# Attention with low-rank weight preparation: work of TensorE regrouped on a six-step cycle

### What is the reference?

```python
def layer(x):
    x = x + attn(layernorm(x))           # x: (4, 4096, 1024), 16 heads of 64
    return x + ffn(layernorm(x))

def attn(x):
    q, k = rope(x @ Wq.T + bq), rope(x @ Wk.T + bk)
    v = x @ Wv.T + bv
    return softmax(q @ k.T / 8) @ v @ Wo.T + bo

def qlora_linear(x, q, scale, bias, la, lb):      # six of them, 1024 x 1024, rank 32
    w = (q / 7.5 - 1.0) * repeat(scale, 16, axis=1)
    return x @ w.T + bias + (x @ la.T) @ lb.T

def ffn(x):                                       # three blocks
    for b in range(3):
        y = gelu(layernorm(qlora_linear(x, ...)))
        x = qlora_linear(y, ...) + x
    return x
```

### Which lines change?

In pairs 0 to 6 a projection has five of its eight matmuls at step 0 and three at step 3 of a six-step cycle (before: three, three and two at steps 0, 2 and 4). Values and sums are issued at step 2 (two values, one sum) and at step 5 (four values, two sums), where before two values and one sum came at every odd step. The low-rank product is a 128-row matmul on a tile with zeros in 96 rows, reloaded for each of six layers, where it was a 32-row one; it is placed with the projections. The last pair gets a plan of its own with one slot in three steps, each output projection whole in its slot, 18 of them instead of 19. The x tiles of the last pair are loaded one in four steps over 64 steps, not one in two over 32, and two other loads there are issued later. The reciprocals on VectorE come two steps earlier, and two or three rotations and the store of the output move by some steps.

```diff
+GROUPS = {3 * g + 2: ((3 * g, 3 * g + 2) if g % 2 == 0 else (3 * g - 1, 3 * g + 3))
+          for g in range(10)}
+GROUPS[31] = (30, 32)
...
+    kinds = ["-S*L*LLLLLL", "LSLLOOLOOLO", "OSOLOOLOLOL", "OSOLOOLOOLO"]
...
             if big:
                 kind, arg = big.pop(0)
-                uses.append((s0 + 6 * b, 5, kind, arg))
+                row.append((s0 + 6 * b, 4, kind, arg))
             if b == 0:
                 if p > 0 or q > 0:
-                    uses.append((s0 + 5, 1, "SEL", 0))
+                    row.append((s0 + 3, 1, "SEL", 0))
+            elif b == 1:
+                row.append((s0 + 9, 1, SINGLE[q][0], 0))
             else:
-                uses.append((s0 + 5 + 6 * b, 3 if b == 4 else 1, SINGLE[q][b - 1], 0))
+                kind = SINGLE[q][b - 1]
+                row.insert(0, (s0 + 6 * b + (2 if kind[0] == "N" else 0), 1, kind, 0))
...
-                        r = 32 * (i % 4)
-                        t.wait_ge(lab_ld, 32 if i < 4 else 64)
+                        t.wait_ge(lab_ld, 32 * (i + 1))
                         t.wait_ge(aux_free, u - 1)
-                        t.matmul(xbank(u), lab[r:r + 32, c * 128:(c + 1) * 128],
-                                 lab[r:r + 32, 1024 + half * 512:1536 + half * 512],
-                                 start=True, stop=True, tile_position=(r, 0)
-                                 ).then_inc(aux_full, 1)
+                        t.matmul(xbank(u), lab[:, c * 128:(c + 1) * 128],
+                                 lab[:, 1024 + half * 512:1536 + half * 512],
+                                 start=True, stop=True).then_inc(aux_full, 1)
...
-                            if kt == 2:
-                                pv(j - 2)
-                                pv(j - 1)
-                            elif kt % 2 == 1 and kt > 1:
-                                pv(j - 1)
-                                pv(j)
...
+                            if kt in GROUPS:
+
+                                a, b = GROUPS[kt]
+                                for k in range(a, b):
+                                    values(j - kt + k)
+                                for k in range(a, b, 2):
+                                    sums(j - kt + k)
+                            for (s0, ns, kind, arg, u) in use_at(p, n):
+                                pq_uses(p, n, s0, kind, arg, u)
...
-                                cuts = (0, 3, 3, 6, 6, 8)
-                                m0, m1 = cuts[n - s0], cuts[n - s0 + 1]
+                            m0, m1 = (0, 5) if n == s0 else (5, 8)
...
                                     o_load(0)
+                                if n % 4 == 2 and n < 64:
+                                    x_load(n // 4)
+                                if n == 52:
                                     o_load(1)
+                                if n == 68:
                                     sy.wait_ge(w_st[0], 64)
                                     sy.wait_ge(w_st[1], 64)
                                     sy.dma_start(wl0[:], w_bf[0]).then_inc(wl_ld[0], 16)
-                                if 2 <= n < 32 and n % 2 == 0:
-                                    x_load(n // 2 - 1)
-                                if n == 33:
-                                    x_load(15)
...
+                    g_.memset(lab, 0.0).then_inc(lab_zero, 1)
+                    g_.wait_ge(lab_zero, 1)
+                    lab_load(0)
```

More of the change, by code:

```diff
@@ L24 @@
 NPB = 6
-SINGLE = [["L", "L", "L", "L"], ["NK0", "L", "L", "NK1"], ["L", "L", "NQ", "BT"], ["BB", "L", "L", "L"]]
-def plan_last():
[L35 to L40, removed]
-        uses.append((s0 + 5, 1, "SEL", 0))
[L42 to L48, removed]
+SINGLE = [["L", "L", "L", "L"], ["L", "NK0", "L", "NK1"], ["L", "L", "NQ", "BT"],
+          ["BB", "L", "L", "L"]]
+GROUPS = {3 * g + 2: ((3 * g, 3 * g + 2) if g % 2 == 0 else (3 * g - 1, 3 * g + 3))
+          for g in range(10)}
+GROUPS[31] = (30, 32)
+def plan_last():
+    kinds = ["-S*L*LLLLLL", "LSLLOOLOOLO", "OSOLOOLOLOL", "OSOLOOLOOLO"]
+    uses, bias = [], 0
+    for q in range(4):
+        for i, c in enumerate(kinds[q]):
+            if c == "*":
+                uses.append((32 * q + 3 * i, 1, "OB", bias))
+                bias += 1
+            elif c != "-":
+                uses.append((32 * q + 3 * i, 1, {"S": "SEL"}.get(c, c), 0))
     return uses
@@ L61, in plan_pair @@
         for b in range(5):
+            row = []
             if big:
                 kind, arg = big.pop(0)
-                uses.append((s0 + 6 * b, 5, kind, arg))
+                row.append((s0 + 6 * b, 4, kind, arg))
             if b == 0:
                 if p > 0 or q > 0:
-                    uses.append((s0 + 5, 1, "SEL", 0))
-            else:
-                uses.append((s0 + 5 + 6 * b, 3 if b == 4 else 1, SINGLE[q][b - 1], 0))
+                    row.append((s0 + 3, 1, "SEL", 0))
+            elif b == 1:
+                row.append((s0 + 9, 1, SINGLE[q][0], 0))
+            else:
+                kind = SINGLE[q][b - 1]
+                row.insert(0, (s0 + 6 * b + (2 if kind[0] == "N" else 0), 1, kind, 0))
+            uses += row
     return uses
@@ L190, in build_nc @@
         lab_ld = sem("lab_ld")
+        lab_zero = sem("lab_zero")
         q_ld = sems("q_ld", 2)
@@ L699, in use_at @@
                 def use_at(p, n):
[L701 to L704, removed]
+                    return [row for row in PLAN[p] if row[0] <= n < row[0] + row[1]]
                 def uses_ended(p, n):
@@ L1017, in scores, with values @@
                                  tile_position=(64, 0)).then_inc(s_done, 1)
-                    def pv(j):
+                    def values(j):
                         p, kt = j // 128, j % 32
@@ L1032, in pv, with sums @@
                                  start=(kt == 0), stop=(kt == 31), tile_position=(0, 64))
[L1033 to L1041, removed]
+                    def sums(j):
+                        kt = j % 32
+                        if kt == 0 and j > 0:
+                            t.wait_ge(d_ev, j // 32)
+                        a0, b0 = (j % NPB) * 1024, ((j + 1) % NPB) * 1024
+                        for i, c0 in enumerate((a0, a0 + 512, b0, b0 + 512)):
+                            ins = t.matmul(ps_d[32 * i:32 * i + 32, :], ones32,
+                                           pp[:, c0:c0 + 512], start=(kt == 0),
+                                           stop=(kt == 30), tile_position=(0, 32 * i))
+                        ins.then_inc(pd_done, 1)
                     def select(u):
@@ new lines, in pq_uses @@
+                    def pq_uses(p, n, s0, kind, arg, u):
+                        if kind == "O":
+                            out_mm(u, arg, 0, 8)
+                        elif kind == "OB":
+                            bias_mm(u, arg)
+                        elif kind == "SEL":
+                            select(u)
+                        elif kind == "L":
+                            lora(u, arg)
+                        elif kind in ("NK0", "NK1", "NQ"):
+                            t.wait_ge(sqq_done, 6 * p + 1 + {"NK0": 2, "NK1": 4, "NQ": 6}[kind])
+                            t.wait_ge(aux_free, u - 1)
+                            norm_mm(t, u)
+                        elif kind == "BT":
+                            t.wait_ge(mx_done, p + 2)
+                            t.wait_ge(aux_free, u - 1)
+                            bound_t(t, u)
+                        elif kind == "BB":
+                            t.wait_ge(pm_done, p + 2)
+                            t.wait_ge(aux_free, u - 1)
+                            bound_b(t, u)
+                        elif n in (s0, s0 + 3):
+                            m0, m1 = (0, 5) if n == s0 else (5, 8)
+                            if kind == "V":
+                                m0, m1 = 2 * m0, 2 * m1
+                            w = p // 2 + 1 if kind == "V" else p + 1
+                            if n == s0:
+                                t.wait_ge(aux_free, u - 1)
+                                if kind == "V":
+                                    t.wait_ge(wv_ld[w % 2], 16 * (w // 2 + 1))
+                                else:
+                                    t.wait_ge(wqk_ld[w % 2], 16 * (w // 2 + 1))
+                            for m in range(m0, m1):
+                                proj_mm(t, w, kind, arg, m, u, xbank(u))
@@ L1178, in p2_act @@
                             bound_bias(s, p + 1)
-                        if j in (896 + 64 + 20, 896 + 96 + 24):
+                        if j in (896 + 64 + 19, 896 + 96 + 28):
                             rstd2(s, 0 if j < 992 else 1)
@@ L1203, in dve_step @@
                         [row for row in PLAN[p - 1] if row[0] + row[1] == 128] if p > 0 else [])
-                ROPES = {(0, 18): ("K", 0, 0), (1, 2): ("K", 1, 1), (1, 12): ("K", 2, 2),
```

(57 more changed lines are left out.)

### Where does the old version spend its time?

The page is one execution under the profiler, slowest core; times in us unless marked ns, Lnnn a source line. Parts: engine busy times, 40 slices in busy tenths (PEclk is TensorE's granted clock), DMA queues, the critical chain, the costliest instruction groups (busy, mean ns, idle before and its releaser), DMA issues.

```text
span 1818.7 us, 32766 instructions; the slowest of 8 cores (1812.0 to 1818.7 us)
## 1 busy us (share of the span) xinstructions
PE 1656.2 (91%) x10754; PEld 617.7 (34%) x10754; DVE 942.4 (52%) x1447; ACT 1425.4 (78%) x1457; POOL 270.8 (15%) x221
## 2 busy tenths in 40 slices
PE   1667999999999999999999999886998899999889
PEld 1443233223223323323322322221223445445334
DVE  4553663653463465565355356434567843443763
ACT  4555999999999999999999999996875485685570
POOL 0010000000000000000000010003324406107720
PEclk9878999999999999999999999998999999999999
DMA  8425222221421321222132152178425010112313
GB/s 247 141 86 92 73 54 47 71 59 32 97 51 36 82 67 39 56 70 65 33 81 57 33 117 59 42 202 221 127 83 182 13 47 1 59 47 78 119 59 150
DMA packets 69583, 148.92 MB, mean 82 GB/s; under 512 B 8752, under 2 KB 28592, under 8 KB 68400
## 3 DMA queue, kind: packets, MB, share of 16 engines
q1 hardware_dynamic: 50544, 116.68, 20.2%
q0 software_dynamic: 18880, 30.16, 9.7%
HBM read 122.95 MB, written 33.03 MB: 86 GB/s over the span
## 4 chain that ended last, share of the span: by engine, by line
PE 74%; ACT 6%; issue 4%; DVE 3%; DMA 2%; DVEq 2%; ACTq 1%; SPq 0%
PE ps_m L1012 15%; PE ps_m L1028 13%; PE ps_m L898 9%; PE ps_x L283 9%; PE ps_m L1038 8%; PE ps_m L867 7%; ACT pp L1184 6%; PE ps_x L276 5%; PE ps_x L1078 3%; DMA prep<-sT_in 2%; PE ps_x L1091 2%; PE ps_x L773 1%; PE ps_m L881 1%; DVE vb L954 1%; DVE pp L971 1%
## 5 line engine op out<-in xcount | busy, mean ns | idle before, releaser
L1184 ACT ACTIVATE pp<-ps_m,biasM 128x1024 bf16<-128x1024 f32 x1024 | 1096.8, 1115 | 111.4 <-PE ps_m L1015 87.2
L1012 PE MATMUL ps_m<-qb,kb 64*128 64x512 bf16 x1024 | 394.5, 388 | 41.1 <-ACT pp L1184 37.0
L1015 PE MATMUL ps_m<-qb,kb 64*128 64x512 bf16 x1024 | 396.6, 390 | 0.0
L1028 PE MATMUL ps_m<-pp,vb 128*64 128x512 bf16 x1024 | 319.9, 394 | 5.0 <-DVE oraw L1216 4.8
L1030 PE MATMUL ps_m<-pp,vb 128*64 128x512 bf16 x1024 | 320.0, 394 | 0.0
L1511 POOL DMA_DIRECT2D prep<-qwT_in x96 | 51.2, 534 | 1097.1 <-DVE prep L1285 1093.6
L1012 PEld LDWEIGHTS ps_m<-qb,kb 64*128 64x128 bf16 x1024 | 94.2, 93 | 336.2 <-issue 335.3
L1038 PE MATMUL ps_m<-pp,mats 128*32 128x512 bf16 x2048 | 205.7, 392 | 0.0
L283 PE MATMUL ps_x<-XT,wqk 128*128 128x512 bf16 x712 | 202.7, 390 | 0.7 <-issue 0.6
L898 PE MATMUL ps_m<-prep,vb 128*128 128x512 bf16 x768 | 175.4, 387 | 0.2
L302 DVE TENSOR_SCALAR raw<-ps_x,cols 128x512 bf16<-128x512 f32 x89 | 66.7, 749 | 187.4 <-PE ps_x L283 187.4
(11 more groups left out here) (135 smaller groups left out, 1858.7 us busy)
## 6 DMA issues: line engine op xcount, KB each, us to landing
prep<-sT_in SPq DMA_DIRECT2D x96, 256.0 KB
xt<-x_in SPq DMA_DIRECT2D x32, 512.0 KB, 5.3
swb<-raw SPq DMA_DIRECT2D x192, 64.0 KB, 2.0
prep<-qwT_in POOLq DMA_DIRECT2D x96, 128.0 KB, 4.2
w_bf<-wout SPq DMA_DIRECT2D x48, 256.0 KB, 4.6
XT<-x_in SPq DMA_DIRECT2D x16, 512.0 KB, 11.1
x2scr<-XT SPq DMA_DIRECT2D x16, 512.0 KB, 2.7
wvb<-x2scr POOLq DMA_DIRECT2D x16, 512.0 KB, 3.6
```

The source lines that it names most:

```text
L1012: t.matmul(ps_s[:, o0:o0 + 512], kb[0:64, k0:k0 + 128], qb_[0:64, q0:q0 + 512], start=True, stop=True, tile_position=(0, 0))
L1015: t.matmul(ps_s[:, o0 + 512:o0 + 1024], kb[64:128, k0:k0 + 128], qb_[64:128, q0:q0 + 512], start=True, stop=True, tile_position=(64, 0)).t ...
L1028: t.matmul(ps_o[0:64, :], vb[:, v0:v0 + 64], pp[:, b0:b0 + 512], start=(kt == 0), stop=(kt == 31), tile_position=(0, 0))
L1184: s.activation(pp[:, (j % NPB) * 1024:(j % NPB) * 1024 + 1024], ps_s[:, (j % 2) * 1024:(j % 2) * 1024 + 1024], AF.Exp, bias=biasM[:, p % 2 ...
```

### How fast was the old version?

| what | value |
|---|---|
| median of 3 runs | 1820.4 us (1818.57 to 1824.58) |
| profiled execution | 1820.21 us, span 1818.7 us |
| TensorE busy | 1656.2 us, 91% |
| ScalarE busy | 1425.4 us, 78% |
| VectorE busy | 942.4 us, 52% |
| exps (L1184) | x1024, 1115 ns each, from 161.4 to 1373.7 us |
| idle of ScalarE before exps | 111.4 us, 87.2 of it until a scores matmul |
| TensorE busy, 560 to 720 us | 157.19 of 160.00 us |
| TensorE busy, 1160 to 1320 us | 133.41 of 160.00 us, granted clock 0.95 |
| L1285 waiting for sT_in, 1160 to 1380 us | 22.9 us in 5 waits |

### What did the forecast say?

TensorE was taken to set the pace in attention while projections run, with lumped steps stalling ScalarE through only two score tiles. Terms: 1820 + 27 + 6 - 18 + 2 = 1837 us; predicted 1836 us, range 1805 to 1858.

### What happened to the run time?

Run time went up by 1.5%.

The kernel after took 1845.95 and 1850.08 us; against the kernel before the ratio is 1.0149, 95% interval 1.0132 to 1.0166. The change makes the kernel 1.5% slower. (Executions in which one die had a lower granted clock and was longer, two of four here, are left out of every time in this document, which is why the median of all four, 1911.49 us, is not used.) The profiled execution took 1845.95 us, its slowest core 1844.4 us.

What follows compares the result with a forecast made beforehand.

Steps and rivals of the forecast that it cites:

- The direction: Whole kernel: slower by over 0.3% at chance 0.67; within 0.3% 0.12, faster by over 0.3% 0.21.
- the main mechanism: Attention pairs: lumped TensorE work in steps 5 and 0 overruns about 0.3 us of slack by some 1.1 us together.
- about five switches of 0.1 us go from each cycle: Six-step cycle on TensorE in attention: about five layout switches removed, work falling from 6.91 to about 6.3 us.
- Pairs 0 to 5, +27 us predicted: Attention pairs 0 to 5: cycle 7.17 to 7.38 us against 6.91, 1.1 us more per 32 steps, +27 us.
- Pair 6, +6 us predicted: Attention pair 6: the longer cycle adds 6 us.
- The last pair, -18 us predicted: Last attention pair: spread x loads recover most of about 19 us of stalls, output projections switch less, -18 us.
- Behind attention, +2 us predicted: Stretch behind attention: one output projection more, +2 us.

### Why was the prediction right?

The prediction was 1836 us, slower, in a range of 1805 to 1858. The measured time is 1846 to 1850 us, 1.5% above before. The direction, the main mechanism and its size held. Two smaller terms were too favourable by 8 and 6 us, which is more than the 10 to 14 us between; smaller differences the other way make up for the rest (2.4 us ahead of the first exp, 2.5 in pair 6).

**The main cause is the lumping of TensorE's work, shown.** The scores have two PSUM tiles, so TensorE can run only a little ahead of ScalarE: scores wait for the exp two steps back. The change takes layout switches away and with them 59 us of TensorE's busy time. But it puts 1.85 us of work into step 5 and 1.51 or 1.73 into step 0 right behind it, where ScalarE needs new scores every 1.00 us. ScalarE stalls about 0.4 to 0.6 us at each of the two, and in the light steps TensorE waits for ScalarE. A cycle of six steps takes 7.12 to 7.34 us where its median was 6.94, and pairs 0 to 6 take 30 us more. Moving two of eight projection matmuls from step 0 to step 3, with the same work and the same switches, brought the cycle with a low-rank product in step 0 from 7.34 to 6.91 us and the kernel from about 1848 to 1819 us. Grouping values and sums in the old kernel without moving the projections gave a cycle of 7.63 us and 1920 us, with 26 us less of TensorE's busy time. Both show that where the pieces stand decides the time here, and not how much TensorE has to do.

**That about five switches of 0.1 us go from each cycle, so that its work falls from 6.91 to about 6.3 us,** was right as far as the trace tells. From start to start, the six steps of the cycle that begins at 626.42 us on TensorE in the new kernel have 1.51 + 0.24 + 1.21 + 1.30 + 0.24 + 1.85 = 6.35 us of work; the third and the fifth term are estimates, from the spacing of the same pieces elsewhere in the trace, as TensorE waits behind them. In the old kernel values start 0.24 us after values, but sums start 0.31 us after the last values; in the new one scores followed by scores cost 0.24 us (627.93 to 628.17), against 0.32 with a switch behind them. The Trainium skill, TensorEngine Tiling (Array Packing), section Key Properties, says that changing the tiling mode drains TensorE, while changing only the tile does not. By that rule the trace agrees: the extra 0.07 to 0.08 us stands at each change of layout and not between tiles of one layout.

**Pairs 0 to 5, +27 us predicted:** 26.2 measured (4.6 + 21.6). The cycle was put at 7.17 to 7.38 us against 6.91, and the 32 steps of a block at 1.1 us more. The block came out at 1.08 us more, but the step from the cycle to the block was not worked out: five such cycles would make 1.3 to 2.4 us. In the trace the last four cycles of a block take 7.15 to 7.52 us and the first only 6.32 where it was 6.93, so a part of this agreement is luck. Another part of the 26.2 is not the lumps: in pairs 3 to 5 the second rotation of Q, moved four steps earlier, waits for its swap DMA, and ScalarE stands still for 1.2 to 2.1 us behind it. That the move causes this is likely and was not tested alone.

**Pair 6, +6 us predicted:** 3.5 measured.

**The last pair, -18 us predicted, is the first step that was mis-sized:** -9.7 measured. The assumption that spreading the x loads recovers most of 19 us of stalls did not hold. Spreading the loads in the old kernel, alone, gave 6.7 us in the last pair and 1812.0 us in all (ratio 0.9945). The waits for scales fell from 22.9 to 1.0 us, but waits of 12.0 us for the quantised weights came in their place: their loads had been about as slow before (7.8 us from issue to landing, 8.3 with the loads spread), behind the wait for the scales. The new kernel adds a stall of its own: the low-rank factors are now reloaded between layers, and in the last pair the next product comes too soon behind the reload. TensorE's row says it, and ScalarE's that follows from it:

```profile
1260.24 0.58 PE L1098 MATMUL ps_x<-prep 128*128 128x512 bf16 x1 [4.64 <-DMA prep<-lb_in]
```

```profile
1261.47 2.12 ACT L1182 ACTIVATE pp<-ps_m,biasM 128x1024 bf16<-128x1024 f32 x2 [4.59 <-PE ps_m L1020]
```

The lumps are in this pair as well, which the prediction left out: it counted only the switches that whole output projections save. Nine times in this pair ScalarE stands still for 1.04 us behind an output projection that is issued whole right after a group of values and sums (four values and two sums in eight of the nine), 9.4 us in all. One of them, first on TensorE and then on ScalarE:

```profile
1286.69 1.68 PE L1086 MATMUL ps_x<-vb,wqk 128*128 128x512 bf16 x7
1288.21 0.38 PE L1086 MATMUL ps_x<-vb,otile 128*128 128x512 bf16 x1
```

```profile
1289.01 3.12 ACT L1182 ACTIVATE pp<-ps_m,biasM 128x1024 bf16<-128x1024 f32 x3 [1.04 <-PE ps_m L1020]
```

No run cuts these projections again, so what they cost is read from the trace alone.

**Behind attention, +2 us predicted, is the second:** 8.3 measured. Nearly all of it lies between the last exp and the first matmul of the FFN, 43.3 us where it was 35.2; from there to the end both kernels take the same (408.9 and 408.7 us). I had counted one output projection more (about 1.7 us). The timeline shows more behind the last exp: sums of the large group of step 29, the projection of step 30 and the group of step 31 all come after it. The large group is the smaller part of it. With values and sums put back to every odd step, and all else as in the new kernel, the stretch still took 41.5 us; with the grouping alone in the old kernel it took 37.1. So most of the 8 us comes with the new plan of the last pair, which neither of these two runs isolates. TensorE also ran at its lower clock there: from 1392 to 1395 us the granted clock was 0.65 in the new kernel, and from 1375 to 1378 us, just as far behind the last exp, it was 1.00 in the old one.

### What carries over to other kernels?

When two engines hand tiles to each other through two buffers, count the work between hand-overs step by step, not per cycle: a step longer than the partner's pitch plus the slack of the second buffer is a stall, and saved work elsewhere does not pay it back. If a regrouping saves overhead, do not put the next large piece right behind the grouped one; here two of eight matmuls moved by three steps were worth 1.7%. Fewer layout switches were worth nothing by themselves: with that better cut, pairs 0 to 6 took the old kernel's time while TensorE was busy for 53 us less in the whole kernel. Work out such a schedule by following the starts of every step, with every small piece in it: it gave 7.68 us where 7.63 was measured. For another schedule, in which one piece of 0.2 us had been left out, it gave 6.95 us for a cycle that took 7.23, and so a gain of 30 us where there was a loss of 12. The left-out piece explains why the gain did not come, and not the loss.

### What did the runs show of the hardware?

- VectorE beside GpSimd: the same scaling of 128 x 512 took 0.69 us alone and 2.58 and 2.79 us while GpSimd added 128 x 1024 float32 (2.36 us each). This was seen in the last pair of the old kernel with its loads spread. In the old kernel as it was, one took 6.83 us beside three such additions in a row (6.97 us).
- Exps of 128 x 1024 record 1.11 us each, but start 1.00 us apart when nothing holds them (five in 5.13 us). The old kernel's longest run, 20 in 20.71 us, had given 1.03 at most.
- A full-array matmul of 512 columns right ahead of another one with the same layout costs 0.22 us (the low-rank product, 633.87 to 634.09 in the timeline of the new kernel). In the old kernel that product used 32 rows, a layout of its own, and cost 0.32 us (600.07 to 600.39).
- A long stall of TensorE costs more than its length: behind the wait of 4.64 us at 1260.24 the granted clock was 0.58 from 1261 to 1265 us, and matmuls of values started 0.42 us apart where they start 0.21 to 0.24 apart in pair 3.
